# A scan and feed-forward layer on eight cores: new orders of all five engines, and identity products ahead of the first tile

## The diff under test

The lists of calls of all engines are put in another order, over the whole run; no call is dropped. TensorE gets 96 products of the identity with itself into a PSUM pair ahead of its first transpose. Three semaphores of the scan's normalisation, which counted both halves together, become one for each half, so that the halves can come in either order. Among the moves: the statistics of quarter 2 go ahead of the first `norm_mul` on VectorE, `rstd(2, 0, 4)` goes ahead of `m_out(1, 0, 0)` on ScalarE; the transposes of quarter 2 go ahead of the first fold on TensorE; GpSimd issues the first load of quarter 2 ahead of the last scan weights; two of the `ffn` calls of quarter 2 go behind the last projections; and `last_add` calls go behind the last scan on VectorE. The diff, cut:

```diff
@@ pe_order
...
-        ("t", 1, 1), ("m", 0, 1, 1), ("m", 1, 0, 0), ("m", 1, 0, 1), ("m", 1, 1, 0), ("f1", 0),
-        ("m", 1, 1, 1), ("f1", 1), ("f1", 2), ("f1", 3), ("t", 2, 0), ("f1", 4), ("f1", 5),
...
+        ("t", 1, 1), ("m", 0, 1, 1), ("m", 1, 0, 0), ("m", 1, 0, 1), ("m", 1, 1, 0),
+        ("m", 1, 1, 1), ("t", 2, 0), ("f1", 0), ("f1", 1), ("f1", 2), ("f1", 3), ("t", 2, 1),
...
-        n2_ready, inv_ready, normed = sem("n2_ready"), sem("inv_ready"), sem("normed")
+        n2_ready = [sem(f"n2_ready{h}") for h in range(2)]
+        inv_ready = [sem(f"inv_ready{h}") for h in range(2)]
+        normed = [sem(f"normed{h}") for h in range(2)]
...
@@ pool_program
             load_ws(0)
             load_ws(1)
             load_first(1, 0)
+            load_first(1, 1)
             load_ws(2)
-            load_first(1, 1)
+            load_first(2)
             load_ws(3)
             load_w1(0)
+            load_w2(0)
             load_w1(1)
-            load_w2(0)
-            load_first(2)
-            for i in (1, 2, 3):
-                load_w2(i)
             load_first(3)
+            load_w2(1)
+            load_w2(2)
+            load_w2(3)
             load_w3(0)
...
@@ tensor_program
             e.wait_ge(id_in, 16)
-            for jt in range(4):
-                turn(0, jt)
+            for _ in range(96):
+                e.matmul(pair("m", 0, 0, 1)[:, 0:128], ident[:, :], ident[:, :],
+                         start=True, stop=True)
+            turn(0, 0)
+            turn(0, 1)
+            turn(0, 2)
+            turn(0, 3)
...
             scan_in(1, 1, 0)
+            scan_in(1, 1, 1)
+            turn(2, 0)
+            turn(2, 1)
             fold1(0)
-            scan_in(1, 1, 1)
             fold1(1)
...
-            for jt in (0, 1, 2):
-                ffn(2, jt)
-            for jt in (0, 1, 2):
-                proj(3, jt)
+            ffn(2, 0)
+            ffn(2, 1)
+            proj(3, 0)
+            proj(3, 1)
+            proj(3, 2)
+            proj(3, 3)
+            ffn(2, 2)
             ffn(2, 3)
...
@@ scalar_program
                 if q >= 1:
-                    e.wait_ge(normed, 2 * (q - 1) + h + 1)
+                    e.wait_ge(normed[h], q)
...
-                if n >= NBT:
+                if n < NBT:
+                    e.wait_ge(normed[n // 2], NQ)
+                else:
                     e.wait_ge(y_ready, n - NBT + 1)
...
+            m_out(0, 1, 0)
             m_out(0, 1, 1)
+            rstd(2, 0, 4)
+            inverse(0, 1)
             m_out(1, 0, 0)
-            inverse(0, 1)
...
-            rstd(2, 0, 4)
-            apply1(2, 0)
-            m_out(1, 1, 1)
...
@@ vector_program
             norm_add(0, 0)
-            stats_out(1, 2, 4)
             norm_sum(0, 0)
...
+            stats_in(2, 0, 4)
             norm_mul(0, 0)
-            up_half_mul(0, 0)
-            up_half_add(0, 0)
             norm_add(0, 1)
             norm_sum(0, 1)
+            up_half_mul(0, 0)
             norm_mul(0, 1)
...
-            stats_in(2, 0, 4)
-            norm_mul(1, 0)
             up_mul(0, 4)
...
```

More of the change, by code:

```diff
@@ L280, in store @@
                             in_=xslot(q, jt)).then_inc(y_out[q], 16)
-            for jt in range(4):
-                load_first(0, jt)
+            load_first(0, 0)
+            load_first(0, 1)
+            load_first(0, 2)
+            load_first(0, 3)
             load_wp()
+            turn_wp(0)
+            turn_wp(1)
+            turn_wp(2)
+            turn_wp(3)
+            turn_wp(4)
+            turn_wp(5)
             load_second(0)
-            for i in range(8):
-                turn_wp(i)
+            turn_wp(6)
+            turn_wp(7)
             load_second(1)
             load_second(2)
-            for jt in range(4):
-                turn(0, jt)
+            turn(0, 0)
+            turn(0, 1)
+            turn(0, 2)
+            turn(0, 3)
             turn(1, 0)
-            store(0, 0)
             turn(1, 1)
             turn(1, 2)
+            turn(1, 3)
+            turn(2, 0)
+            turn(2, 1)
+            store(0, 0)
             store(0, 1)
-            turn(1, 3)
+            turn(2, 2)
             store(0, 2)
-            turn(2, 0)
             store(0, 3)
+            turn(2, 3)
             store(1, 0)
-            turn(2, 1)
             store(1, 1)
-            turn(2, 2)
             store(1, 2)
-            turn(2, 3)
-            store(1, 3)
-            for jt in (0, 1, 2):
-                store(2, jt)
             turn(3, 0)
             turn(3, 1)
-            store(2, 3)
+            store(1, 3)
             turn(3, 2)
             turn(3, 3)
-            for jt in range(4):
-                store(3, jt)
+            store(2, 0)
+            store(2, 1)
+            store(2, 2)
+            store(2, 3)
+            store(3, 0)
+            store(3, 1)
+            store(3, 2)
+            store(3, 3)
             for q in range(NQ):
@@ L327, in load_ws @@
             def load_ws(i):
+                if i == 0:
+                    e.wait_ge(x_in[0][0], 16)
                 e.dma_start(out=ws[:, i], in_=ws_d[i]).then_inc(ws_in[i], 16)
@@ L370, in pool_program @@
             load_first(1, 0)
+            load_first(1, 1)
             load_ws(2)
-            load_first(1, 1)
+            load_first(2)
             load_ws(3)
             load_w1(0)
+            load_w2(0)
             load_w1(1)
-            load_w2(0)
-            load_first(2)
-            for i in (1, 2, 3):
-                load_w2(i)
             load_first(3)
+            load_w2(1)
+            load_w2(2)
+            load_w2(3)
             load_w3(0)
[L382 to L385, removed]
-            load_last()
-            for n in range(6, 16):
-                rstd2(n)
+            load_w3(1)
+            load_w3(2)
+            load_w3(3)
+            rstd2(0)
+            rstd2(1)
+            rstd2(2)
+            rstd2(3)
+            rstd2(4)
+            rstd2(5)
+            load_last()
+            rstd2(6)
+            rstd2(7)
+            rstd2(8)
+            rstd2(9)
+            rstd2(10)
+            rstd2(11)
+            rstd2(12)
+            rstd2(13)
+            rstd2(14)
+            rstd2(15)
         def tensor_program(e):
@@ L721, in scalar_program @@
             e.activation(sx[:, 0:1], one[:, :], AF.Ln)
[L722 to L725, removed]
-            turned_out(0, 0)
[L727 to L731, removed]
+            rstd(0, 0, 1)
+            rstd(0, 1, 2)
+            shift0(0)
+            shift0(1)
+            apply1(0, 0)
@@ L732, in scalar_program @@
+            rstd(0, 2, 3)
+            shift0(2)
+            apply1(0, 1)
+            rstd(0, 3, 4)
+            turned_out(0, 0)
+            shift0(3)
+            turned_out(0, 1)
+            turned_out(0, 2)
+            turned_out(0, 3)
             m_out(0, 0, 0)
             rstd(1, 0, 2)
+            rstd(1, 2, 4)
             m_out(0, 0, 1)
+            apply1(1, 2)
             turned_out(1, 0)
+            inverse(0, 0)
             turned_out(1, 1)
-            rstd(1, 2, 4)
-            apply1(1, 2)
@@ L763, in scalar_program @@
             fold1_out(4)
-            turned_out(2, 2)
             stats_act(3, 1)
+            scale_wp(0)
             fold1_out(5)
-            turned_out(2, 3)
             stats_act(3, 2)
+            stats_act(3, 3)
+            scale_wp(1)
+            scale_wp(2)
             fold1_out(6)
+            fold1_out(7)
+            m_out(2, 0, 0)
+            m_out(2, 0, 1)
+            rstd(3, 0, 4)
+            apply1(3, 0)
             cast(0)
-            stats_act(3, 3)
-            rstd(3, 0, 4)
@@ L773, in scalar_program @@
-            fold1_out(7)
-            apply1(3, 0)
+            m_out(2, 1, 0)
+            m_out(2, 1, 1)
             apply1(3, 1)
-            m_out(2, 0, 0)
+            apply1(3, 2)
+            scale_wp(3)
+            scale_wp(4)
             turned_out(3, 0)
-            apply1(3, 2)
-            m_out(2, 0, 1)
+            fold2_out(0)
+            apply1(3, 3)
+            inverse(2, 1)
             turned_out(3, 1)
-            apply1(3, 3)
-            m_out(2, 1, 0)
-            inverse(2, 0)
@@ L784, in scalar_program @@
[L784 to L797, removed]
+            scale_wp(5)
+            scale_wp(6)
+            turned_out(3, 2)
+            turned_out(3, 3)
+            fold2_out(1)
@@ L851, in scalar_program @@
             moments(3, 2)
-            tanh(2, 3)
             moments(3, 3)
+            tanh(2, 2)
             apply2(3, 2)
             apply2(3, 3)
-            for jt in range(4):
-                tanh(3, jt)
+            tanh(2, 3)
+            tanh(3, 0)
+            tanh(3, 1)
+            tanh(3, 2)
+            tanh(3, 3)
         def vector_program(e):
@@ L990, in up_mul @@
                 if l == 1:
-                    e.wait_ge(normed, 2 * q + 2)
+                    for h in range(2):
```

(218 more changed lines are left out.)

158 lines of the change are left out of this document (72 added, 86 removed), and 18 rows, old and new, of the table order.

## What the kernel has to compute

```python
xa = layernorm(x)                                  # no weights
xn = rms_norm(xa)
M = (xn @ W_m.T).reshape(B, T, 256, 2, 2)          # 2x2 matrices
M = M / maximum(sqrt(sum(M * M)), 1e-6)            # norm over each matrix
S = parallel_prefix_matmul(M)                      # S[t] = M[t] @ ... @ M[0]
h = (S @ v_vec).reshape(B, T, 512)
x = x + xa + out_scale * (h @ W_proj.T)
z = layernorm(x)
y = x + tanh(z @ weight @ aux_weight1 @ aux_weight2 + bias)
```

## Where the time went without the edit

| what | value |
|---|---|
| median of 3 runs | 261.86 us |
| the profiled execution | 262.68 us, span of its slowest core 261.0 us |
| spans of the eight cores | 257.4 to 261.0 us |
| TensorE products busy | 218.0 us (84%) |
| VectorE busy | 201.8 us (77%) |
| ScalarE busy | 170.9 us (65%) |
| GpSimd busy | 32.9 us (13%) |
| DMA | 41.19 MB, mean 158 GB/s |
| chain that ended last | PE 52%, ACT 17%, DVE 13%, issue 11%, DMA 4% |

### One profiled run, no edit

How to read it: one execution, slowest core, us unless ns; L and a number is a source line. 1 busy time by engine, 2 the same in 40 slices (tenths; PEclk the granted TensorE clock), 3 DMA queues, 4 the chain that set the end, 5 groups by cost and what they waited for, 6 DMA issues and landing times.

```text
span 261.0 us, 3637 instructions; the slowest of 8 cores (257.4 to 261.0 us)
## 1 busy us (share of the span) xinstructions
PE 218.0 (84%) x1056; PEld 100.9 (39%) x1056; DVE 201.8 (77%) x334; ACT 170.9 (65%) x251; POOL 32.9 (13%) x59
## 2 busy tenths in 40 slices
PE   0047979999939872499999999999999999999983
PEld 0033434444324421245444444444444444443331
DVE  0488598599967893978999999798999889872143
ACT  2182389632169998879958589859577774457731
POOL 2434001000000000000000031223432110011100
PEclk9999999999979998589999999999999999999999
DMA  5799999999950593004845239322894954334364
GB/s 74 257 163 247 237 166 171 277 233 216 287 97 1 166 241 79 0 0 171 215 101 208 115 100 279 64 45 40 257 308 121 222 141 131 154 161 80 115 209 161
DMA packets 28810, 41.19 MB, mean 158 GB/s; under 512 B 22387, under 2 KB 22387, under 8 KB 26614
## 3 DMA queue, kind: packets, MB, share of 16 engines
q1 hardware_dynamic: 25376, 24.13, 31.8%
q0 software_dynamic: 3120, 16.78, 29.3%
q10 hardware_dynamic: 294, 0.05, 0.1%
HBM read 35.70 MB, written 8.39 MB: 169 GB/s over the span
## 4 chain that ended last, share of the span: by engine, by line
PE 52%; ACT 17%; DVE 13%; issue 11%; DMA 4%; ACTq 0%; DVEq 0%; SPq 0%
PE ps L484 17%; PE ps L421 13%; PE ps L449 11%; PE ps L464 9%; ACT xnT L619 3%; DMA xs<-x 3%; DVE bn L877 2%; DVE bn L878 2%; PE ps L479 2%; ACT xn L611 2%; ACT sq L635 2%; ACT xn L599 2%; ACT xn L609 2%; PE ps L407 2%; DVE tmp L959 1%
## 5 line engine op out<-in xcount | busy, mean ns | idle before, releaser
L421 PE MATMUL ps<-xnT,ws 128*128 128x512 bf16 x256 | 62.3, 402 | 3.7 <-ACT xnT L619 3.7
L484 PE MATMUL ps<-w,xnT 128*128 128x512 bf16 x256 | 57.9, 379 | 2.3 <-DMA xnT<-w 2.3
L421 PEld LDWEIGHTS ps<-xnT,ws 128*128 128x128 bf16 x256 | 25.9, 103 | 36.9 <-issue 11.4
L407 PE MATMUL ps<-ident_sb,xn 128*128 128x128 bf16 x128 | 11.8, 252 | 31.9 <-ACT xn L599 25.1
L484 PEld LDWEIGHTS ps<-w,xnT 128*128 128x128 bf16 x256 | 24.9, 98 | 32.9 <-issue 3.2
L435 PE MATMUL ps<-w,w 128*128 128x512 bf16 x128 | 29.6, 388 | 0.8 <-ACT xnT L619 0.8
L464 PE MATMUL ps<-wpb,hT 128*128 128x512 bf16 x128 | 29.9, 379 | 0.0
L449 PE MATMUL ps<-w,w 128*128 128x512 bf16 x128 | 28.8, 379 | 0.0
L631 ACT ACTIVATE ab<-ps 128x1024 f32<-128x1024 f32 x16 | 16.3, 1021 | 16.8 <-PE ps L421 16.8
L360 POOL TENSOR_SCALAR ve<-ss 128x1 f32<-128x1 f32 x16 | 7.7, 479 | 126.6 <-ACT xn L673 83.2
L407 PEld LDWEIGHTS ps<-ident_sb,xn 128*128 128x128 bf16 x128 | 9.7, 113 | 35.8 <-issue 34.4
(11 more groups left out here) (90 smaller groups left out, 305.7 us busy)
## 6 DMA issues: line engine op xcount, KB each, us to landing
w<-w_ffn POOLq DMA_DIRECT2D x8, 512.0 KB, 24.1
xs<-x POOLq DMA_DIRECT2D x2, 2048.0 KB, 34.4
xs<-x SPq DMA_DIRECT2D x2, 2048.0 KB, 9.0
y<-xs SPq DMA_DIRECT2D x8, 512.0 KB, 3.2
xs<-x SPq DMA_DIRECT2D x4, 512.0 KB, 9.7
ws<-w_scan POOLq DMA_DIRECT2D x4, 512.0 KB, 13.3
xs<-x POOLq DMA_DIRECT2D x2, 1024.0 KB, 16.3
w<-w_ffn1t POOLq DMA_DIRECT2D x2, 1024.0 KB, 30.5
```

Of the source, the lines that this page charges most:

```text
L407: mm = e.transpose(out[:, 128 * g:128 * (g + 1)], xn1[:, jt, 128 * g:128 * (g + 1)], ident[:, :])
L421: mm = e.matmul(pair("m", q, h, ep)[:, 512 * e2:512 * (e2 + 1)], ws[:, job, e2, g, :], xnT[:, q % 2, g, :], start=(g == 0), stop=(g == 7))
L484: mm = e.matmul(pair("f", q, jt)[:, 512 * c:512 * (c + 1)], xnT[:, q % 2, g, 128 * jt:128 * (jt + 1)], w123[:, g, 512 * c:512 * (c + 1)], ...
```

## Timing with the edit

Run time went down by 5.3%.

| kernel | median | ratio to the kernel before, 95% interval |
|---|---|---|
| before | 261.88 us | |
| changed | 247.63 us (247.54 to 248.13, 4 runs) | 0.9468, 0.9444 to 0.9493 |

The account below looks back on a forecast made before the run. The prediction took TensorE to bound the kernel, busy 218.0 of 261.0 us. Its terms summed as 261.9 - 1 - 16 + 12 - 2 = 254.9, and about 1 us for small waits: 256 us, range 246 to 266.

Parts of the forecast that it names:

- 16 us of holes won: TensorE's holes of 4.67 us before 76.07 and 8.32 us at 108.08, with slow products behind each: 16 us removable.
- 1 us at the start: First 32 scan products on TensorE: identity products should give back about 3 us there, of which 1 us was counted.
- 2 in the tail: Last quarter on TensorE: products of quarter 2 behind the last projections cover its waits, counted as 2 us gained.
- 12 us of new waiting for the load of quarter 2: TensorE from 58 to about 70 us: VectorE and ScalarE stand still for the load, about 12 us new idle time.
- 1 us of small waits: Added to the sum of 254.9 us: about 1 us for new small waits, no place given.
- the second hole: TensorE's hole of 8.32 us at 108.08, put down to ScalarE taking the last quarter's statistics inside the fold.
- it lands near 53; I see nothing in the new queue order that hurries it: First load of quarter 2: issued at 20.0 us, one of its kind taking up to 36.2 us, landing near 53.
- the 268 us: Strongest way to the other side: load lands at 56 us, ScalarE's folded work piles up, second hole not won.

## Review

### Why the prediction was wrong in its size

The prediction gave 256 us, 5.9 us faster, from 16 us of holes won, 1 us at the start and 2 in the tail, against 12 us of new waiting for the load of quarter 2 and 1 us of small waits. The time was 247.63 us, 14.3 us faster. The direction was right. The 12 us of new waiting never came, and the holes gave 2 to 3 us more than forecast; against that, the start lost 3.6 us and the tail gave nothing. That these misses partly offset each other is luck.

**The main cause.** The gain is idle time of TensorE that is gone: the load of quarter 2 no longer queues behind 3 MB of weights, its statistics are taken early, and the other lists keep TensorE fed from there. TensorE's idle time between 57 and 122 us fell from 15.72 us (holes of 4.67, 0.78, 1.95 and 8.32) to 1.35 us. Measured to the first product of the second fold, 122.67 us before and 105.56 after, with 1.8 us of transposes still to come after, this is 15.3 us, the start's loss already taken off. From there to the end of the last product both kernels take the same within 0.3 us. Two things are each needed for it. With GpSimd's list of loads alone put back the kernel took 263.2 us, and with the statistics of quarter 2 alone put late it took 263.0 us: either way the whole gain goes. They are not enough: added alone to the kernel before, they gave 258.7 us, since the second hole stayed at 8.32 us and TensorE waited 2.55 us for the scan weights that then stand behind the load. With VectorE's order of two scans alone put back the changed kernel took 255.9 us, so that order is worth 8.3 us. The gain belongs to the lists of several engines together, and shares of it can't be added. The new lists of TensorE and of ScalarE were not put back alone, so what each of them is worth stays open.

**The step that failed: "it lands near 53; I see nothing in the new queue order that hurries it".** From this landing of the first load of quarter 2 the prediction had its 12 us of new idle time. The load landed before 41.55 us and nobody waited for it. I had read that a load of its kind takes 36.2 us and taken this as its own time, shared with the weights. It was time in a queue. From 10 to 60 us of the kernel before, the DMA view shows:

```profile
q0 software_dynamic: 1837, 9.93, 96.0%
q1 hardware_dynamic: 160, 0.55, 2.7%
```

All that GpSimd issues, x and weights, moves in the one software queue, here 9.93 of about 10.5 MB, and its packets fill 96.0% of the time of the DMA engines. Before, a fourth piece of scan weights, both halves of the first feed-forward weight and a piece of the second were issued ahead of quarter 2 and behind the rest: 512, 1024, 1024 and 512 KB as they land. After the change these four stand behind it. With them ahead again the load landed at 55.7 us, 29.7 us after its issue, against 11.2. The Trainium skill's page "DMA: Bandwidth & Descriptors", in the section "SWDGE vs HWDGE vs iDMA", says that only one such queue is allocated for what GpSimd issues; the rows above agree with it. Both lists stood in the diff, and the sum of what was issued ahead would have shown it.

**The price of that wait was about right.** The prediction said about 10 us at VectorE and 12 us at TensorE, if the load came at 53, and 268 us if it came at 56 and nothing of the second hole was won. With the old list of loads put back it came at 55.7, VectorE waited 14.43 us and TensorE 14.20, and the time was 263.2 us, 15.6 us more than with the new list. So the way from a late load to a hole at TensorE was right, and the landing time was wrong; the 268 us were 5 us too many.

**The removable holes: 16 us forecast, somewhat more came, for a reason that was half wrong.** TensorE's idle time from 57 to 122 us fell by 14.4 us, and about 3.8 us more came from the slow products behind the two holes, which are gone too. In the kernel before they were groups of 8 in 1.01 us instead of 0.61, and these two of 16, which take 3.62 at full speed:

```profile
76.98 4.57 PE L435 MATMUL ps<-w,w 128*128 128x512 bf16 x16
...
108.89 5.69 PE L421 MATMUL ps<-xnT,ws 128*128 128x512 bf16 x16
```

The prediction put both holes down to ScalarE, which takes the statistics of quarter 3 inside the fold. For the first hole, 71.4 to 76.07 us, this can't be: ScalarE's timeline before shows that it waits for the late statistics of quarter 2 there, and starts on those of quarter 3 only at 86.31.

```profile
69.76 0.21 ACT L584 ACTIVATE lnin<-lnin 128x8 f32<-128x8 f32 x1 [3.97 <-DVE lnin L889]
...
86.31 1.06 ACT L609 ACTIVATE xn<-xs 128x1024 bf16<-128x1024 f32 x1
```

That hole closed with the early load and statistics of quarter 2 alone. The second hole does follow ScalarE's statistics of quarter 3, but no single wait holds it. With the early load and statistics in the kernel before, and the transposes of quarter 3 moved behind the scan products, the time was 259.1 us; with one wait of ScalarE taken away as well it was 259.2, and with two 260.1. Each time a hole moved to another place where ScalarE or TensorE waits for what an earlier list entry holds.

**The start: 1 us forecast as a gain, 3.6 us lost.** The forecast was that the identity products would make the first scan products faster. The last scan product of quarter 1 ends 0.2 us later than before, although 3.45 us of fold work no longer stand ahead of it. VectorE now splits the bias first, and the bias comes later than the first tile of x: the wait ends at 12.04 us, the statistics begin at 14.88, before at 9.57. With the bias put behind the statistics the kernel took 245.5 us, so 2.1 us of the whole time were lost to this; the rest of the 5.5 us by which the scan products then start earlier is hidden, because TensorE waits 4.66 us for the rows of quarter 1.

The identity products gave nothing: without them the kernel took 247.61 us. TensorE stands idle for 4.64 us behind them, and between 20 and 30 us the granted clock is 0.50, the 1.2 GHz level (the figure ahead of the DMA share in this row; from 10 to 20 us it is 0.96):

```profile
20.00:30.00 10.00, 6.29 (x38) 4.05 (x39) 8.24 (x22) 6.84 (x12) 2.86 (x5) 0.50 1.02 270
```

With the bias put back no idle time lies between the products and the first transposes, and 31 recorded scan products take 6.85 us instead of 9.64 for 32. That the identity products bring this speed is argued and not shown, since no run has the bias put back without them. The Trainium skill's page "TensorE: Matmul & The Clock Gate", in the section "Part 1: The HAM clock gate (the "warmup" mystery)", says that the array's default state is the slow one and that activity releases it; the row above agrees, with 0.50 after 4.64 us of idle time.

**The tail: 2 us forecast, about none came.** Products of quarter 2 were to cover TensorE's waits in the last quarter. The two holes of 0.57 and 1.68 us are gone, but new ones take nearly as much: 0.43 us at 121.75, for ScalarE, and 1.51 us at 195.58, for VectorE's residual.

### What to carry to other kernels

Before a load is given a landing time, add up what its own queue was given ahead of it: a time to landing that is read from another list can be mostly queue (here 11.2 us of the 29.7 were left when 3 MB of weights no longer stood ahead). Where every engine runs a fixed list, a hole's price belongs to all lists that meet in it; closing one wait alone often only moves it, and an order that is better with its data early can be worse with them late. Work that fills an engine's first wait must itself be ready earlier than what it stands ahead of, and a load that is moved ahead makes what now stands behind it later.

### What was not expected of the hardware

The 2 MB load of quarter 2 took 11.2 us from its issue in the changed kernel and at least 29.6 us with GpSimd's list alone put back. The record of the granted clock does not tell the speed at the start: without the identity products it is 1.00 in the stretch from 20 to 30 us (third figure from the end below), and 32 products from 26.51 us on still take 9.11 us, where 48 later ones of the changed kernel take 10.52.

```profile
20.00:30.00 10.00, 7.29 (x41) 4.34 (x41) 8.39 (x20) 5.83 (x10) 2.88 (x5) 1.00 1.01 284
```
